# Feed-forward layers of a vision tower on 19 packs of up to 127 tokens, with three groups' columns carried in the others

## Chip, cores and metric

One Trainium2 chip, one core. The time is that of one launch in microseconds, taken on the device. All data is fp32.

## The reference, cut to what matters

64 images of 3 x 96 x 96 become 36 patch tokens each, plus a class token: 37 tokens of 192 numbers. Three layers follow, and nothing is shared between images but the weights.

```python
h = tok_ref(x, ...)                       # layer norm of 5-shift patches, then @ W
h = concat([cls_tok, h])                  # 37 tokens per image
h = h + attn_ref(layernorm(h))            # one head
z = layernorm(h); normed = ln(z, g1, b1)
# router: the 6 lowest scores of an image get 12-head attention, the others a mix
h_ = z + where(mask, attn_out, mix_out)
n2 = ln(h_, g2, b2)
out = h + h_ + gelu(n2 @ W1 + bf1) @ W2 + bf2      # W1 192 x 768, W2 768 x 192
```

The last line is the feed-forward layer. It treats each token by itself, so tokens of any images can share a matmul.

## The kernel before, in words

**Groups, units, tiles.** Three images are a group of `GT` = 111 tokens. There are 22 groups; group `ODD` = (3, 1, 2), the last, holds one image and is computed at full width. `TILES` (L33) lays them out as 4 tiles of 2 units, with 2 groups a unit in tile 0 and 3 in the others; a key `(i, u, g)` is tile, unit, group.

**Token packs.** The token layer (`patch`, L941 on PE) already works on 19 packs instead of 22 groups: `CARRIED` (L41) names three groups without a pack, whose tokens ride in `EXTRA` = 16 more rows of the others (127 rows). SP copies their results from `raw` to `moved` (L377), and `sums` and `token` on DVE read them there.

**Feed-forward.** For each unit `flip4` turns the normalised tokens into columns (PE transposes, then ACT L577 and DVE L846 copy them to `z2T`). `up` is six steps a unit: for each 128 of the 768 hidden numbers PE multiplies `w1` with all columns of the unit, 333 or 222, into one of two `spare` banks (L1103, L1104), and ACT writes Gelu to `gelu_t` (L584). `down` is one step a group: six matmuls with 111 columns of `gelu_t` as weights and `w2` as the moving side (L1115); DVE adds `base` (L853) and SP stores 111 rows (L392). An fp32 matmul shows as two instructions. `base` is `h + bf2 + hid`, written by POOL in `pick` (L455) and `flip4` (L471).

**Order.** All five engines walk one list of steps, `ORDERS` (L127): a prologue and four turns written out by hand. `prev_`, `old_`, `next_` and `after_` name the tile one or two back or ahead, so `prev_up.3` in turn 2 is tile 1. `TURN_0` belongs to tile 0. Each engine takes, in that order, the steps it has a function for, and waits at semaphores; nothing overtakes on an engine. A unit's own chain is patch, sums, token, norm1, flip1, uv, score, weigh, attend, norm2, flip2, project, router, rank, pool, pick, query, logits, shares, flip3, context, out, scatter, norm3, flip4, up, down. PE has little else to hide a wait of one unit than the steps of the other unit and the `patch`, `up` and `down` steps written between.

**Loads and stores.** SP issues all DMAs from one queue: weights first, then `x_col` of the next tile when `patch` has used the last (L380), `x_row` when `squares` has (L386), `moved`, and the stores. The square roots are `pow` on POOL (L429, L441), and POOL also scales the softmax of `shares` (L461). ACT needs one table for Exp (`score` L522, `project` L541, `logits` L562) and another for Gelu (L584); copies and squares run under either.

Of the kernel before, what the change touches and what calls it, by code (L numbers as in the profile page):

```python
# [75 lines left out]
for _name, _n in (("ident", 128), ("same", GT), ("before", GT), ("same_sel", SEL), ("slot_no", SEL), ("head_mask", HS),  # L76
# [19 lines left out]
    sums.0 prev_logits.1 prev_context.0 prev_shares.1 patch.3 prev_out.0 token.0 prev_flip3.1 squares.5 prev_scatter.0  # L96
    next_squares.0 patch.4 prev_context.1 prev_norm3.0 patch.5 prev_flip4.0 norm1.0 sums.1 prev_out.1 prev_up.0 flip1.0
    prev_scatter.1 prev_up.1 prev_up.2 prev_up.3 token.1 uv.0 prev_norm3.1 next_squares.1 prev_up.4 prev_flip4.1 prev_up.5
    norm1.1 next_squares.2 prev_up.6 flip1.1 score.0 uv.1 weigh.0 score.1 attend.0 prev_down.0 weigh.1 prev_up.7 norm2.0
    next_patch.0 flip2.0 next_squares.3 attend.1 norm2.1 next_squares.4 project.0 router.0 flip2.1 rank.0 prev_up.8  # L100
    prev_up.9 pool.0 project.1 router.1 next_squares.5 pick.0 rank.1 next_patch.1 query.0 pick.1 logits.0 pool.1 query.1
    shares.0 next_patch.2 logits.1 next_patch.3 flip3.0 prev_up.10 shares.1 context.0 prev_down.1 flip3.1 out.0 prev_up.11
    after_squares.0 after_squares.1
# [3 lines left out]
    sums.0 prev_scatter.0 prev_context.1 prev_norm3.0 old_down.2 token.0 old_down.3 prev_flip4.0 prev_out.1 norm1.0  # L107
    patch.4 prev_scatter.1 prev_up.0 prev_up.1 flip1.0 sums.1 prev_up.2 uv.0 prev_norm3.1 token.1 prev_flip4.1 score.0
    weigh.0 norm1.1 next_patch.0 prev_up.3 attend.0 flip1.1 prev_up.4 prev_up.5 next_squares.2 uv.1 prev_up.6 norm2.0
    score.1 weigh.1 flip2.0 prev_up.7 prev_down.0 attend.1 project.0 norm2.1 router.0 flip2.1 next_squares.3 rank.0 pool.0  # L110
# [7 lines left out]
    prev_flip4.0 norm1.0 old_down.3 prev_norm3.1 prev_up.0 flip1.0 sums.1 prev_up.1 prev_up.2 prev_up.3 token.1 uv.0
    prev_flip4.1 score.0 weigh.0 norm1.1 old_down.4 old_down.5 flip1.1 attend.0 uv.1 norm2.0 score.1 weigh.1 flip2.0
    prev_up.4 prev_up.5 attend.1 norm2.1 project.0 router.0 flip2.1 prev_up.6 rank.0 pool.0 project.1 pick.0 router.1  # L120
    rank.1 prev_up.7 query.0 pool.1 pick.1 prev_up.8 logits.0 query.1 prev_down.0 logits.1 shares.0 prev_down.1 shares.1
# [1138 lines left out]
```

## Time and profile before

| | |
|---|---|
| median of 3 runs | 359.36 us (357.83 to 359.41) |
| the profiled execution | 358.86 us |
| its span | 357.1 us |
| PE busy | 337.0 us, 94% |
| DVE, ACT, POOL busy | 60%, 49%, 20% |
| `down` on PE (L1115) | 264 instructions, 45.3 us |
| `up` on PE (L1103, L1104) | 192 instructions, 333 or 222 columns |
| `patch` on PE (L948) | 272 instructions, 47.6 us |
| the last store | 37 rows, 27.8 KB |

The span is that of the hardware profiler, from first to last instruction; the execution's own time is 1.8 us longer. PE is the engine of the matmuls, DVE the vector engine, ACT the one for functions and scaled copies, POOL the general one, SP the one that issues DMAs. Matmuls overlap in the pipeline, so the mean of one (326 ns for 192 columns) is about twice the time from one to the next.

### The profile page before, as it was taken

The page shows a single profiled execution, that of the slowest core. Times are in us where ns is not written, and L with a number is a line of the kernel's source. Part 1 is how long each engine was busy: PE and PEld are TensorE (multiplying, and loading weights), DVE is VectorE, ACT ScalarE, POOL GpSimd, SP SyncE. Part 2 cuts the span into 40 slices and gives each one's busy share as a digit, 9 for nine tenths or more (in the row PEclk, how much of TensorE's full clock was granted, in tenths as well). Part 3 has the DMA queues.
Part 4 walks back from the last instruction along what each step waited for, and adds up shares of the span by engine and source line. Part 5 has one row for each costly group of instructions (what it writes and reads, how often), then busy time and mean ns, then how long its engine had stood idle before and what let it go on. Part 6 is the DMA issues. An engine that isn't in the chain of part 4 may idle for free. (4 is left out here: it accounts for less than half of the span.)

```text
span 357.1 us, 6476 instructions
## 1 busy us (share of the span) xinstructions
PE 337.0 (94%) x1972; PEld 283.4 (79%) x1972; DVE 216.0 (60%) x780; ACT 173.6 (49%) x567; POOL 71.8 (20%) x80
## 2 busy tenths in 40 slices
PE   3699799998999999989999999999999999999996
PEld 3699668798888877989786867979688669988685
DVE  1451695668873664678964457688856566867101
ACT  2132423695467777354247774545243775631410
POOL 3000111222330114221331012421321122402200
PEclk9999999999999999999999999999999999999999
DMA  7999999848645000550410000000000000000001
GB/s 176 232 263 231 213 213 241 185 122 185 169 99 146 11 2 3 148 112 13 96 35 3 9 0 3 10 3 1 19 2 20 2 1 2 17 14 29 0 18 36
DMA packets 12913, 27.53 MB, mean 77 GB/s; under 512 B 951, under 2 KB 8621, under 8 KB 12519
## 3 DMA queue, kind: packets, MB, share of 16 engines
q1 hardware_dynamic: 12879, 27.12, 32.8%
q8 instruction: 16, 0.26, 0.3%
q14 instruction: 18, 0.15, 0.1%
HBM read 25.09 MB, written 1.82 MB: 75 GB/s over the span
## 5 line engine op out<-in xcount | busy, mean ns | idle before, releaser
L948 PE MATMUL ps<-w_eff,x_col 120*127 120x193 f32 x272 | 47.6, 328 | 0.1
L1115 PE MATMUL ps<-w,late 128*111 128x192 f32 x264 | 45.3, 326 | 0.0
L948 PEld LDWEIGHTS ps<-w_eff,x_col 120*127 120x127 f32 x272 | 44.4, 189 | 0.8 <-issue 0.4
L1115 PEld LDWEIGHTS ps<-w,late 128*111 128x111 f32 x264 | 42.7, 176 | 0.4
L498 ACT ACTIVATE x_row<-x_row 111x588 f32<-111x588 f32 (+1 forms) x88 | 34.0, 391 | 3.9 <-DMA x_row<-in_x_row_dram 3.9
L584 ACT ACTIVATE late<-ps 128x333 f32<-128x333 f32 (+1 forms) x48 | 20.2, 424 | 30.7 <-PE ps L1104 30.4
L1103 PE MATMUL ps<-z2T,w 97*128 97x333 f32 (+1 forms) x96 | 33.1, 426 | 0.3 <-DVE z2T L846 0.3
L1104 PE MATMUL ps<-z2T,w 96*128 96x333 f32 (+1 forms) x96 | 32.5, 420 | 0.0
L429 POOL TENSOR_TENSOR sc<-sc,cst 111x3 f32<-111x3 f32 (+1 forms) x16 | 13.1, 820 | 62.7 <-DVE sc L671 54.2
L888 PE MATMUL ps<-late,gb 120*111 120x192 f32 x68 | 15.9, 388 | 8.7 <-DMA late<-in_w_tok_dram 5.3
L441 POOL TENSOR_TENSOR sc<-sc,cst 111x6 f32<-111x6 f32 (+1 forms) x8 | 10.1, 1261 | 66.9 <-DVE sc L671 66.9
L1104 PEld LDWEIGHTS ps<-z2T,w 96*128 96x128 f32 x96 | 18.2, 190 | 6.6
L675 DVE TENSOR_SCALAR e<-h,mv,sc 111x192 f32<-111x192 f32 x44 | 16.3, 422 | 11.6 <-POOL sc L441 10.1
L447 POOL TENSOR_TENSOR tmp<-tmp,late 111x576 f32<-111x576 f32 (+1 forms) x8 | 9.7, 1213 | 62.4 <-DVE tmp L777 62.4
L888 PEld LDWEIGHTS ps<-late,gb 120*111 120x111 f32 x68 | 13.9, 216 | 9.4 <-issue 9.2
L562 ACT ACTIVATE probs<-ps,lsc 108x111 f32<-108x111 f32 x44 | 14.8, 361 | 11.3 <-DVE lsc L797 11.2
L481 ACT ACTIVATE uT<-ps 96x333 f32<-96x333 f32 (+1 forms) x32 | 12.7, 416 | 14.5 <-PE ps L962 12.4
L1103 PEld LDWEIGHTS ps<-z2T,w 97*128 97x128 f32 x96 | 16.2, 190 | 4.2 <-issue 0.6
L853 DVE TENSOR_TENSOR base<-ps,base 111x192 f32<-111x192 f32 x22 | 7.7, 353 | 19.5 <-PE ps L1115 17.7
L962 PE MATMUL ps<-eT,w_qk 96*96 96x333 f32 (+1 forms) x64 | 17.9, 422 | 1.3 <-DVE eT L702 1.3
L937 PE MATMUL ps<-cst,e 111*96 111x111 f32 x132 | 17.7, 259 | 0.8 <-DVE e L675 0.7
L604 DVE SCALAR_TENSOR_TENSOR w_eff<-late,gb,w_eff 120x192 f32<-120x192 f32 x26 | 10.7, 419 | 12.3 <-ACT w_eff L481 11.5
(139 smaller groups left out, 711.5 us busy)
## 6 DMA issues: line engine op xcount, KB each, us to landing
x_row<-in_x_row_dram SPq DMA_DIRECT2D x6, 1260.0 KB, 7.2
x_col<-in_x_col_dram SPq DMA_DIRECT2D x5, 952.5 KB, 8.7
x_col<-in_x_col_dram SPq DMA_DIRECT2D x3, 1428.8 KB, 22.7
late<-in_w_tok_dram SPq DMA_DIRECT2D x5, 450.0 KB, 11.2
out_dram<-base SPq DMA_DIRECT2D x21, 83.2 KB
x_row<-in_x_row_dram SPq DMA_DIRECT2D x2, 840.0 KB, 23.0
late<-in_w_tok_dram SPq DMA_DIRECT2D x2, 360.0 KB, 15.2
wz<-in_wz_dram SPq DMA_DIRECT2D x1, 673.8 KB, 19.8
```

Of the source, the lines that this page charges most:

```text
L429: g.tensor_tensor(dst[:, 0:n], src[:, 0:n], half[:, 0:n], ALU.pow).then_inc(s[ready], US)
L498: a_.activation(part, part, ACT.Square, scale=n ** 0.5, accum_out=sq[u][:, g, c:c + 1])\
L562: a_.activation(pr[u][:, k, :], bank(u, c)[0:HS, g * GT:(g + 1) * GT], ACT.Exp, bias=lsc[u][:, 1, k:k + 1], scale=DH ** -0.5, accum_out=ls ...
L584: a_.activation(gelu_t[u][:, m, 0:t.tok(u)], spare(m)[:, 0:t.tok(u)], ACT.Gelu).then_inc(s["gelu_done"], UP)
L675: v.tensor_scalar(e[u][:, g, :], src[u][:, g, :], mv[u][:, no, g, 0:1], sc[u][:, r, g:g + 1], ALU.subtract, ALU.mult).then_inc(s[name], t. ...
L888: norms = t.matmul(bank(0, 1)[0:GT, 0:D], beta[j][k].broadcast_to((KP, GT)), w_slot[j][k], start=(j == 0 and k == 0), stop=(j == CH - 1))
L937: last = t.transpose(bank(u, banks[c])[0:DH2, g * GT:(g + 1) * GT], src[u][:, g, c * DH2:(c + 1) * DH2], ident[0:GT, 0:GT])
L948: last = t.matmul(spare(k)[0:PP, 0:WCOL], x_col[u][:, j, g * PP:(g + 1) * PP], w_eff[:, j, :], start=(j == 0), stop=(j == CH - 1))
L962: last = t.matmul(bank(u, 2 - 2 * m)[0:DH2, 0:tile.tok(u)], w_qk[:, c, m * DH2:(m + 1) * DH2], eT[u][0:DH2, c, 0:tile.tok(u)], start=(c == ...
L1103: t.matmul(o, w1[:, 0, m * 128:(m + 1) * 128], z2T[u][:, 0, 0:tile.tok(u)], start=True, stop=False)
L1104: t.matmul(o, w1[0:DH2, 1, m * 128:(m + 1) * 128], z2T[u][0:DH2, 1, 0:tile.tok(u)], start=False, stop=True)\
L1115: last = t.matmul(spare(k)[0:GT, 0:D], gelu_t[u][:, m, g * GT:(g + 1) * GT], w2[:, m, :], start=(m == 0), stop=(m == FC - 1))
```

## The change

The feed-forward layer gets packs of its own. Groups (0,0,1), the one-image group, which moves to (1,1,2), and (2,0,2) have none; they are carried in 17 of the other 19, 16 tokens each. ACT and DVE copy such a group's columns to `z_held`, and POOL copies them from there into columns 111 to 126 of the packs of `z2T`. Its `h + bf2 + hid` is made in `base_held`, and SP copies it into rows 111 to 126 of `base`. `up` and `gelu_t` run over packs 127 columns apart, `down` has up to 127 tokens, and a carrying pack has two stores. The token layer's carried groups change to (1,1,2), (2,1,2) and (3,1,2), and all orders are new.

```diff
-CARRIED = {(2, 1, 2): 7, (3, 0, 2): 7, (3, 1, 2): 3}
+CARRIED = {(1, 1, 2): 3, (2, 1, 2): 7, (3, 1, 2): 7}
-ODD = (3, 1, 2)
+ODD = (1, 1, 2)
+FF_PACKS = [key for key in ((i, u, g) for i in range(NT) for u in range(len(TILES[i])) for g in range(TILES[i][u]))
+            if key not in ((0, 0, 1), ODD, (2, 0, 2))]
+FF_CARRIED = {(0, 0, 1): range(1, 8), ODD: (8, 9, 16), (2, 0, 2): (10, 11, 12, 13, 14, 15, 17)}
+FF_CARRY = {FF_PACKS[k]: (x, part) for x, packs in enumerate(FF_CARRIED.values()) for part, k in enumerate(packs)}
+EP = GT + EXTRA
+FT = GROUPS * EP
...
...
-    start.0 attn.0 squares.0 patch.0 bias.0 patch.1
+    start.0 bias.0 squares.0 squares.1 patch.0 attn.0
# TURN_0, whole
-    sums.0 token.0 squares.1 patch.2 norm1.0 squares.2 squares.3 patch.3 qk.0 flip1.0 sums.1 token.1 uv.0 score.0 rows.0
-    norm1.1 weigh.0 rows.1 rows.2 flip1.1 attend.0 rows.3 uv.1 norm2.0 score.1 flip2.0 weigh.1 next_patch.0 attend.1
-    norm2.1 project.0 router.0 flip2.1 rank.0 pool.0 next_squares.0 project.1 pick.0 router.1 next_squares.1
-    next_squares.2 rank.1 next_patch.1 query.0 pick.1 next_squares.3 logits.0 pool.1 next_squares.4 query.1 next_patch.2
-    shares.0 flip3.0
+    sums.0 token.0 patch.1 patch.2 squares.2 patch.3 norm1.0 squares.3 qk.0 flip1.0 sums.1 uv.0 token.1 score.0 norm1.1
+    weigh.0 rows.0 rows.1 flip1.1 attend.0 rows.2 uv.1 norm2.0 score.1 flip2.0 weigh.1 next_squares.0 rows.3
+    next_squares.1 attend.1 project.0 router.0 rank.0 next_squares.2 norm2.1 next_patch.0 flip2.1 pick.0 project.1
+    router.1 next_squares.3 rank.1 pool.0 next_squares.4 query.0 pool.1 next_patch.1 logits.0 pick.1 next_patch.2 shares.0
+    query.1 flip3.0
# TURN_1 (after), its start and end
+    sums.0 prev_logits.1 squares.5 prev_context.0 patch.3 prev_out.0 prev_shares.1 token.0 prev_flip3.1 next_squares.0
+    prev_scatter.0 next_squares.1 patch.4 prev_context.1 next_patch.0 prev_norm3.0 sums.1 prev_flip4.0 prev_out.1
+    prev_up.0 prev_up.1 norm1.0 flip1.0 prev_scatter.1 token.1 prev_up.2 prev_norm3.1 prev_up.3 uv.0 next_squares.2
+    score.0 prev_flip4.1 norm1.1 weigh.0 next_patch.1 flip1.1 attend.0 norm2.0 next_squares.3 uv.1 next_squares.4 score.1
...
+    project.1 router.1 pick.0 rank.1 prev_up.5 prev_up.6 pool.1 query.0 pick.1 prev_up.7 prev_up.8 query.1 logits.0
+    logits.1 shares.0
# TURN_2 (after), its start
+    sums.0 patch.3 patch.4 prev_flip3.0 old_up.9 prev_shares.1 prev_context.0 old_up.10 prev_flip3.1 next_patch.0 token.0
...
# TURN_3 (before), around the end of tile 2
-    prev_down.2 flip3.0 prev_up.9 flip3.1 context.0 prev_up.10 prev_up.11 context.1 out.0 prev_down.3 scatter.0
-    prev_down.4 norm3.0 out.1 prev_down.5 flip4.0 scatter.1 up.0 up.1 norm3.1 up.2 up.3 up.4 flip4.1 up.5 up.6 up.7 up.8
# TURN_3 (after), the same
+    prev_down.1 prev_up.10 shares.1 flip3.0 prev_up.11 flip3.1 context.0 prev_down.2 context.1 out.0 scatter.0 prev_down.3
+    norm3.0 out.1 prev_down.4 flip4.0 scatter.1 norm3.1 up.0 up.1 up.2 up.3 flip4.1 up.4 up.5 up.6 up.7 up.8 up.9 up.10
...
# SP
+            def scatter(t, u):
+                held = list(FF_CARRIED)
+                if t.i >= 2:
+                    sp.wait_ge(s[out_sem[t.i % 2]], sum(stored[t.i % 2:t.i:2]))
+                for g, (x, part) in enumerate(t.ff_carrying(u)):
+                    j, w, _ = held[x]
+                    Tile(sp, j).unit("base2", w)
+                    a, n = EXTRA * part, min(EXTRA, GT - EXTRA * part)
+                    sp.dma_start(base[t.i % 2][u][GT:GT + n, g, :], base_held[a:a + n, x, :]).then_inc(s[f"d_base{t.i}{u}"], 16)
# POOL, in flip4, ahead of the wait for z2_done
+                for p, y, part, c in t.ff_runs(u):
+                    j, w, _ = list(FF_CARRIED)[y]
+                    Tile(pool, j).unit("z2T_a", w)
+                    Tile(pool, j).unit("z2T_d", w)
+                    o = HELD * y + EXTRA * part
+                    g.tensor_copy(z2T[u][0:DH2].rearrange("p k (g t) -> p k g t", t=EP)[:, :, p:p + c, GT:],
+                                  z_held[:, :, o:o + c * EXTRA].rearrange("p k (g t) -> p k g t", t=EXTRA)).then_inc(s["z2T_x"], 1)
...
+                if k < n:
+                    y = base_held[:, x:x + 1, :]
+                    g.tensor_tensor(y, y, hid[u][:, k:n], ALU.add).then_inc(s["base2"], US // 2)
# DVE, down
+                if t.ff_carrying(u):
+                    dve.wait_ge(s[f"d_base{t.i}{u}"], 16 * len(t.ff_carrying(u)))
+                v.tensor_tensor(y, spare(k)[0:m, 0:D], y, ALU.add).then_inc(s["fin_done"], t.gs(u, g, t.ff(u)))
...
+                    if tile.ff_carrying(u):
+                        pe.wait_ge(s["z2T_x"], moves(pe, tile.i, u))
+                n = tile.ff_cols(u)
...
+                n = tile.ff_tokens(u, g)
                 for m in range(FC):
-                    last = t.matmul(spare(k)[0:GT, 0:D], gelu_t[u][:, m, g * GT:(g + 1) * GT], w2[:, m, :],
+                    last = t.matmul(spare(k)[0:n, 0:D], gelu_t[u][:, m, g * EP:g * EP + n], w2[:, m, :],
                                     start=(m == 0), stop=(m == FC - 1))
```

## Rows read from the trace of the kernel before

**Rows 1.** The page's first part: busy time, share of the span, instructions of each engine

```profile
PE 337.0 (94%) x1972; PEld 283.4 (79%) x1972; DVE 216.0 (60%) x780; ACT 173.6 (49%) x567; POOL 71.8 (20%) x80
```

**Rows 2.** Busy time by stage: stretch and length, engines, granted clock, DMA share, GB/s

```profile
0.00:38.90 38.90, 29.03 (x148) 27.81 (x148) 14.56 (x43) 11.10 (x37) 3.65 (x17) 1.00 0.99 227
...
38.90:353.80 314.90, 307.94 (x1824) 255.54 (x1824) 201.09 (x737) 162.49 (x531) 68.17 (x63) 1.00 0.25 59
```

**Rows 3.** Chain that ended last: start us, us, what

```profile
341.49 0.56 PE ps L1104 x2
...
342.05 11.72 PE ps L1115 x72
```

**Rows 4.** Groups by line and shape, PE: x count, busy us, mean ns, idle before

```profile
L948 PE MATMUL ps<-w_eff,x_col 120*127 120x193 f32 x272 | 47.6, 328 | 0.1
...
L1115 PE MATMUL ps<-w,late 128*111 128x192 f32 x264 | 45.3, 326 | 0.0
```

**Rows 5.** DMA issues, 80 to 100 us: KB each, us to landing

```profile
x_col<-in_x_col_dram SPq DMA_DIRECT2D x1, 1428.8 KB, 9.8
```

**Rows 6.** Timeline of PE, 38 to 42 us: start, us, what, idle before and releaser

```profile
38.93 1.54 PE L915 MATMUL ps<-w_attn 96*96 96x192 f32 x8 [1.20 <-DMA w_attn<-in_attn_dram]
...
40.90 0.46 PE L937 MATMUL ps<-cst,e 111*96 111x111 f32 x3 [0.25 <-DVE e L675]
```

**Rows 7.** DMA issues, 0 to 40 us: the two loads of tile 1, unit 0

```profile
x_col<-in_x_col_dram SPq DMA_DIRECT2D x1, 1428.8 KB, 22.7
...
x_row<-in_x_row_dram SPq DMA_DIRECT2D x1, 1260.0 KB, 26.7
```

**Rows 8.** Timeline, 55 to 58 us, PE and ACT: tile 0, behind `score.1`

```profile
55.36 0.71 PE L937 MATMUL ps<-cst,e 111*96 111x111 f32 x4
...
57.52 0.73 ACT L481 ACTIVATE tmp<-ps,sc 111x192 f32<-111x192 f32 x2
```

**Rows 9.** Timeline of PE, 183 to 189 us: tile 2, from the last of `score.0`

```profile
183.16 0.82 PE L970 MATMUL ps<-w_attn,eT 96*111 96x192 f32 x4
...
188.04 1.20 PE L991 MATMUL ps<-tmp,probs 111*111 111x192 f32 x6 [0.31 <-ACT tmp L481]
```

**Rows 10.** Timeline, 301 to 310 us, PE and POOL: tile 3, `logits.0` and `shares.0`

```profile
301.52 1.31 PE L1058 MATMUL ps<-uT,qblk 99*108 99x111 f32 x12
...
308.44 1.44 POOL L461 TENSOR_TENSOR probs<-probs,lsc 108x666 f32<-108x666 f32 x1 [3.95 <-DVE lsc L802]
```

**Rows 11.** Timeline, 318 to 320 us, PE and ACT: tile 3, `out.0`

```profile
318.46 0.49 PE L1084 MATMUL ps<-wo,ctxT 96*72 96x192 f32 x2
...
319.05 0.33 ACT L481 ACTIVATE ao<-ps 72x192 f32<-72x192 f32 x1 [1.32 <-PE ps L1084]
```

**Rows 12.** Timeline of PE: two of the stalls ahead of `context`

```profile
156.59 1.35 PE L1075 MATMUL ps<-prT,late 111*96 111x108 f32 x12 [0.90 <-ACT prT L481]
...
313.60 1.32 PE L1075 MATMUL ps<-prT,late 111*96 111x108 f32 x12 [0.47 <-DVE prT L813]
```

**Rows 13.** Timeline of PE, 65 us: the stall ahead of `pool.0` in tile 0

```profile
64.92 0.90 PE L1025 MATMUL ps<-tmp,cst 111*111 111x193 f32 x4 [0.36 <-ACT tmp L481]
```

**Rows 14.** Timeline of ACT, 203 to 205 us: a table load and what follows it

```profile
203.11 1.28 ACT L584 ACT_TABLE_LOAD   x1
...
204.40 0.45 ACT L584 ACTIVATE late<-ps 128x333 f32<-128x333 f32 x1
```

**Rows 15.** Groups by line and shape: DVE, and one of POOL

```profile
L807 DVE SCALAR_TENSOR_TENSOR hid<-tmp,mom,hid 111x192 f32<-111x192 f32 x22 | 16.2, 787 | 0.1
...
L692 DVE SCALAR_TENSOR_TENSOR h<-raw,mom,tmp 111x192 f32<-111x192 f32 x19 | 6.9, 413 | 0.0
...
L471 POOL TENSOR_TENSOR base<-base,hid 111x576 f32<-111x576 f32 x6 | 8.6, 1438 | 2.4 <-issue 2.4
```

**Rows 16.** Timeline, 77 to 82 us: `next_patch.2` on PE, the load behind it on SP

```profile
77.30 2.87 PE L948 MATMUL ps<-w_eff,x_col 120*127 120x193 f32 x16
...
81.53 0.56 SPq L335 DMA_DIRECT2D x_col<-in_x_col_dram  x1
```

More of the change, by code:

```diff
@@ L93 @@
 """
 TURN_1 = """
[L96 to L103, printed above, removed]
+    sums.0 prev_logits.1 squares.5 prev_context.0 patch.3 prev_out.0 prev_shares.1 token.0 prev_flip3.1 next_squares.0
@@ new lines @@
+    prev_scatter.0 next_squares.1 patch.4 prev_context.1 next_patch.0 prev_norm3.0 sums.1 prev_flip4.0 prev_out.1
+    prev_up.0 prev_up.1 norm1.0 flip1.0 prev_scatter.1 token.1 prev_up.2 prev_norm3.1 prev_up.3 uv.0 next_squares.2
+    score.0 prev_flip4.1 norm1.1 weigh.0 next_patch.1 flip1.1 attend.0 norm2.0 next_squares.3 uv.1 next_squares.4 score.1
+    weigh.1 flip2.0 next_squares.5 next_patch.2 attend.1 project.0 norm2.1 router.0 flip2.1 rank.0 prev_up.4 pool.0
+    project.1 router.1 pick.0 rank.1 prev_up.5 prev_up.6 pool.1 query.0 pick.1 prev_up.7 prev_up.8 query.1 logits.0
@@ L104 @@
+    logits.1 shares.0
 """
 TURN_2 = """
[L107 to L110, printed above, removed]
@@ L111 @@
-    project.1 router.1 rank.1 pick.0 pool.1 query.0 pick.1 prev_down.1 query.1 logits.0 logits.1 shares.0 next_patch.1
-    shares.1
+    sums.0 patch.3 patch.4 prev_flip3.0 old_up.9 prev_shares.1 prev_context.0 old_up.10 prev_flip3.1 next_patch.0 token.0
+    prev_out.0 prev_context.1 old_up.11 prev_scatter.0 old_down.0 prev_out.1 next_patch.1 prev_norm3.0 prev_flip4.0
+    norm1.0 prev_scatter.1 prev_up.0 sums.1 flip1.0 prev_norm3.1 token.1 prev_up.1 prev_up.2 uv.0 score.0 old_down.1
+    prev_flip4.1 weigh.0 norm1.1 old_down.2 flip1.1 attend.0 uv.1 norm2.0 score.1 weigh.1 flip2.0 prev_up.3 prev_up.4
@@ L113 @@
+    attend.1 norm2.1 project.0 router.0 flip2.1 prev_up.5 rank.0 next_squares.0 pool.0 project.1 pick.0 next_squares.1
+    router.1 next_squares.2 rank.1 prev_down.0 query.0 pick.1 logits.0 pool.1 next_patch.2 shares.0 next_squares.3 query.1
+    prev_down.1 flip3.0
 """
 TURN_3 = """
-    sums.0 patch.2 prev_flip3.0 old_up.8 prev_flip3.1 prev_context.0 old_up.9 prev_context.1 old_up.10 prev_out.0
-    squares.4 patch.3 token.0 prev_scatter.0 prev_out.1 prev_norm3.0 old_up.11 prev_scatter.1 old_down.2 squares.5
@@ L118 @@
[L118 to L121, printed above, removed]
-    prev_down.2 flip3.0 prev_up.9 flip3.1 context.0 prev_up.10 prev_up.11 context.1 out.0 prev_down.3 scatter.0
@@ L123 @@
-    prev_down.4 norm3.0 out.1 prev_down.5 flip4.0 scatter.1 up.0 up.1 norm3.1 up.2 up.3 up.4 flip4.1 up.5 up.6 up.7 up.8
-    up.9 up.10 up.11 down.0 down.1 down.2 down.3 down.4 down.5
+    sums.0 prev_logits.1 old_up.6 prev_context.0 token.0 patch.3 prev_out.0 old_down.2 squares.4 prev_shares.1 squares.5
+    prev_scatter.0 patch.4 old_up.7 prev_flip3.1 prev_norm3.0 old_up.8 sums.1 prev_context.1 prev_flip4.0 old_up.9 norm1.0
+    old_up.10 old_up.11 prev_out.1 flip1.0 prev_up.0 prev_up.1 prev_up.2 token.1 prev_up.3 prev_scatter.1 uv.0
@@ new lines @@
+    prev_norm3.1 score.0 prev_flip4.1 norm1.1 weigh.0 old_down.3 flip1.1 prev_up.4 attend.0 norm2.0 uv.1 score.1 weigh.1
+    old_down.4 flip2.0 prev_up.5 prev_up.6 attend.1 norm2.1 project.0 router.0 flip2.1 rank.0 prev_up.7 project.1 router.1
+    pick.0 rank.1 prev_up.8 pool.0 pick.1 query.0 pool.1 prev_up.9 logits.0 query.1 prev_down.0 logits.1 shares.0
+    prev_down.1 prev_up.10 shares.1 flip3.0 prev_up.11 flip3.1 context.0 prev_down.2 context.1 out.0 scatter.0 prev_down.3
+    norm3.0 out.1 prev_down.4 flip4.0 scatter.1 norm3.1 up.0 up.1 up.2 up.3 flip4.1 up.4 up.5 up.6 up.7 up.8 up.9 up.10
@@ L125 @@
+    up.11 down.0 down.1 down.2 down.3 down.4 down.5
 """
@@ L198, in vit_tower @@
         eT = per_unit("eT", [KM, 2, UT])
-        z2T = per_unit("z2T", [DH2 + 1, 2, UT])
+        z2T = per_unit("z2T", [DH2 + 1, 2, FT])
+        z_held = sb("z_held", [DH2, 2, len(FF_CARRIED) * HELD])
         prT = per_unit("prT", [GT, 2, GROUPS * HS])
@@ L289, in turns, with moves @@
                         do[name](t, k)
+        def moves(eng, i, u):
+            return sum(len(Tile(eng, j).ff_runs(w)) for j in range(i + 1) for w in range(UNITS) if (j, w) <= (i, u))
         def bank(u, k):
@@ L322, in vit_tower @@
         out_rows = out.rearrange("b n d -> (b n) d")
-        stored = [16 * sum(TILES[i]) for i in range(NT)]
+        stored = [16 * sum(1 + (key in FF_CARRY) for key in FF_PACKS if key[0] == i) for i in range(NT)]
         out_sem = ["out_even", "out_odd"]
@@ L419, in attn @@
                     fill(z2T[u][DH2:, 0, :], 1.0)
+                    if u == 0:
+                        fill(z_held[:], 0.0)
                     fill(zselT[u][DH2:, 0, :], 1.0)
@@ L583, in up @@
                     t.before("dn_mm", u)
-                a_.activation(gelu_t[u][:, m, 0:t.tok(u)], spare(m)[:, 0:t.tok(u)], ACT.Gelu).then_inc(s["gelu_done"], UP)
+                a_.activation(gelu_t[u][:, m, 0:t.ff_cols(u)], spare(m)[:, 0:t.ff_cols(u)], ACT.Gelu).then_inc(s["gelu_done"], UP)
             turns(act, dict(
```

111 lines of the change are left out of this document (78 added, 33 removed).

## The prediction, made before the changed kernel was run

> **What bounds the kernel now.** I read the busy times first, then the stages, then the chain that ended last, then single stretches. PE, the matrix engine, is busy 337.0 of 357.1 us [rows 1], so 20.1 us are idle. By stage [rows 2]: 9.9 us go before 38.9 us, while the 16 DMA engines are 0.99 busy with weights; 7.0 us go between 38.9 and 353.8 us, over 314.9 us of work; the last 3.3 us are the final add and the last store. The granted clock is 1.00 in both stages, the 2.4 GHz level, and nothing in the change makes PE idle longer than it does now, so I leave the clock alone. The chain ends in 72 matmul instructions of `down` back to back [rows 3]. PE work removed in the middle is therefore worth its full time as long as the idle 7.0 us do not grow, and whether they grow is set by the hand-written orders: each step of a unit waits for DVE, ACT or POOL, and only the other steps written between hide that wait.
>
> **The sum.** One execution took 358.86 us, with a span of 357.1; the median of the three runs is 359.36 (357.83 to 359.41), 0.5 above it. I sum against 358.86. A difference under 0.5% (1.8 us) can't be told from none.
>
> (1) `down` goes from 22 groups to 19 packs. A group is 6 matmuls of two instructions; 72 instructions take 11.72 us [rows 3], 0.163 each. 3 x 12 x 0.163 = **-5.86**.
>
> (2) `up` keeps its 96 matmuls and gets fewer columns. Seventeen packs carry 16 more, three groups of 111 go, and the last pack of a unit is cut to 111 where it carries nothing: 19 x 127 - 2 x 16 = 2381 instead of 2442. A pair over 333 columns takes 0.56 us [rows 3], 1.69 ns a column; 61 columns x 12 matmuls = **-1.24**.
>
> (3) The weights of `down` are 127 wide for the 17 carrying packs. `patch` is loaded 127 wide: 47.6/272 = 175 ns against 45.3/264 = 172 [rows 4], 0.8 of it for its extra column. Between 0 and 204 x 2.6 ns = 0.5; I take **+0.3**.
>
> (4) The last store grows from 37 rows to 111, since the one-image group moves from the end to tile 1: 55 KB more. At the 1428.8 KB in 9.8 us of [rows 5] that is 0.4; between 0 and 0.4, taken as **+0.3**.
>
> (5) Start. PE waits for `w_attn` until 38.93 and then 0.25 us for `e` [rows 6]. ACT now squares both groups of unit 0 before it evicts patches, so `sums.0` is free earlier, and only the 0.25 can go: **-0.25**. SP asks for the rows of tile 1, unit 0 before its columns. Those landed 22.7 us after their issue and the rows 26.7 [rows 7]; 1260 KB at 227 GB/s [rows 2] puts the columns up to 5.6 us later. `attend.1`, `project.0` and `rank.0` now stand ahead of their first use, `next_patch.0`, on PE, and are about as long. Between 0 and 5.6; I take 0, and 0.7 for the range.
>
> (6) Waits that lose cover; each is the time needed now, less the PE work written between.
> - Tile 0, `score.1` to `attend.1`. The next step starts at 55.36 and the first scaled copy is done at 57.52 + 0.37 = 57.89 [rows 8]: 2.5 needed. Now `next_patch.0` stood there; after it `flip2.0` and `rows.3` do, 8 instructions of about 0.2 us, 1.7. **+0.9**.
> - Tile 1, `score.0` to `attend.0`. The twin of tile 2 took 188.04 - 183.16 = 4.9 less 0.15 of overlap with 0.31 idle [rows 9], so 4.7 with a table load in it. The new fill is a value product, `flip4.1`, one `patch` and `flip1.1`, 0.65 + 0.4 + 2.65 + 0.55 = 4.2. **+0.5**.
> - Tile 1, `logits.0` to `flip3.0`. Logits end 1.3 after 301.52, POOL's shares at 308.44 + 1.44 [rows 10]: 7.0 needed with an exp table load. The fill is `logits.1` and two patches, 6.4. **+0.6**.
> - Tile 3, `out.0` to `scatter.0`. `down.3` stood between and nothing does now. PE ends about 318.8, the copy `ao` at 319.38 [rows 11], plus a handover: **+0.65**.
> - `flip3` to `context`. Here PE idles 0.90 and 0.47 and in two other places [rows 12]. The fill shrinks in tiles 1 and 2 to one short step, but the copies are no longer queued behind the exps. The two ends are 1.3 less and 1.7 more; nearest to the present, **0**.
> - Gone: 0.36 before `pool.0` of tile 0 [rows 13], since seven steps are put between, and the 0.31 of [rows 9]: **-0.67**.
>
> (7) At no cost: 8 POOL copies into `z2T`, two more adds in each of 3 units, 17 small DMAs `base_held` to `base`, a wait of DVE for them, and one more memset ahead of `pick`. POOL is 20% busy [rows 1], and its copy comes before its wait for `z2_done`, while DVE works on the norm. If that cover is gone, each copy adds its own length to `scatter` to `flip4`: nothing to 1.44 us by the largest add [rows 15]. On SP, `scatter` waits for `base2` of the carried group before its DMAs; queued behind are loads and stores. For `(0,0,1)` and `(2,0,2)` that wait is written some steps behind POOL's `flip4` of the group, for the one-image group a turn later. The DMAs land long before `down`.
>
> Sum: -5.86 - 1.24 + 0.3 + 0.3 - 0.25 + 0.9 + 0.5 + 0.6 + 0.65 - 0.67 = -4.8, so 358.86 - 4.8 = **354.1 us**.
>
> **A rule against the change.** The written order makes ACT alternate between Exp and Gelu 24 times instead of 22. A load takes 1.28 us, from 203.11, and the Gelu after it starts at 204.40 [rows 14]: no drain follows. Two more are 2.6 us on an engine busy 49%, and where they sit on a chain they are in (6). The Trainium skill (ScalarE: Activation LUTs, "What ACT_TABLE_LOAD costs") adds about 1.38 us of drain to the 1283 ns, 2.66 us a switch. By it the two would be 5.3 us of ACT time and the two chains in (6) with a load would each miss 1.4 us more, 356.9 in all. The row shows the opposite, so that course has no chance in what follows.
>
> **Rivals.**
> - *The cover holds everywhere*: the orders were laid out anew and some waits of mine vanish because an earlier stall gives slack. Then only (1) to (5) and the two waits gone count: -7.4, 351.5; with idle unchanged, 352.3. For it: 7.0 us idle in 315 now. Against: the fills above are short by count.
> - *POOL blocks DVE.* DVE's `hid` update takes 787 ns where the same form takes 413 [rows 15], while POOL's shares run. New POOL copies may do this to `norm3` and `flip4`: 8 copies x the 0.37 us between the two, 357.1. Against: no fill between `scatter` and `flip4` falls under today's smallest. The Trainium skill (SBUF: State Buffer, "Who interferes with whom") says the loser of the shared port blocks until the other's whole instruction ends; by it the price is that of whole copies.
> - *The gain goes into stalls*: idle grows by over 5 us through jams in DVE's order at the heads of the turns. 358.5, no change.
> - *Slower: the columns of tile 2 come late.* `next_patch.0` of tile 2 moves from the last third of the turn to just behind `context.1` of tile 0. The load is issued at 81.53, after `next_patch.2` ended near 80.1 [rows 16], and lands 9.8 us later [rows 5]: 11.2 us after it. The PE work then written between is about 11. PE waits in order, so all lateness counts. It decides from 6.6 us late on; at the 22.7 us of [rows 7] it would be 13 late, 367 us. Against: the queue is less full at 81 us than at 33.
> - *It doesn't do what it says*: fewer instructions would not show; a hundredth.
>
> **Chances.** My forecast 0.45; cover holds 0.30; POOL blocks DVE 0.10; gain into stalls 0.09; late columns 0.05; nothing changed 0.01. Faster by over 0.5% are the first three, 0.85; within it the fourth and the last, 0.10; slower 0.05. The range goes from 351.3, full gain with `context` improved, to 357.4: 354.1 with 1.7 at `context`, 0.7 of late columns and 0.9 of POOL.
>
> **What would show it.** `down` with 228 instructions instead of 264 and about 39.3 us busy; `up` still 192; PE busy near 330.2; between 38.9 us and the end of PE about 8.5 us idle, with 0.5 to 1 us ahead of `attend` in tiles 0 and 1 and ahead of `scatter.0` in tile 3; 24 table loads. I am wrong if PE waits for a DMA on `x_col`, if idle in the middle is over 12 us, or if `up` waits for POOL's copy.

## The result, and the profile after

The changed kernel took **354.78 us** (median of 4 runs, 354.05 to 355.62); the kernel before, run beside it, 359.14 (357.83 to 359.41). The ratio is 0.9886, 95% interval 0.9853 to 0.992: 1.1% faster, 4.4 us. The forecast was 354.1, range 351.3 to 357.4. The profiled execution is the slowest of the four: 355.62, span 353.5.

The page's first part, the stages, and the groups by shape (x count, busy us, mean ns, idle before):

```profile
PE 331.9 (94%) x1936; PEld 275.8 (78%) x1936; DVE 216.2 (61%) x780; ACT 175.2 (50%) x572; POOL 74.8 (21%) x95
```

```profile
0.00:40.40 40.40, 28.86 (x149) 27.80 (x149) 14.67 (x43) 11.50 (x40) 5.08 (x19) 0.92 0.99 218
40.40:350.10 309.70, 302.99 (x1788) 248.03 (x1788) 201.19 (x736) 163.69 (x534) 69.68 (x76) 1.00 0.27 61
```

```profile
L1213 PE MATMUL ps<-w,late 128*127 128x192 f32 x180 | 31.5, 328 | 0.0
L1213 PE MATMUL ps<-w,late 128*111 128x192 f32 x24 | 4.2, 326 | 0.0
L1213 PE MATMUL ps<-w,late 128*126 128x192 f32 x24 | 4.2, 326 | 0.0
```

Against [rows 1, 2]: 36 PE instructions fewer. From PE's wait for `w_attn` to its end, the middle stage took 314.9 us and now takes 309.7, **5.2 less**, where the sum had 5.1. PE's busy time in it fell by 4.95 (307.94 to 302.99), and its idle time went from 7.0 to 6.7 us. The profiled execution gives 1.5 of it back at the start, where `w_attn` is waited for until 40.40 instead of 38.93, at a granted clock of 0.92 instead of 1.00. `down` (`L1213`) has 228 instructions and 39.9 us, against 45.3 in [rows 4].

Three stretches of PE's timeline, in tiles 0, 1 and 3 (start, us, what, idle before and releaser), and the end of the chain:

```profile
58.33 0.87 PE L1085 MATMUL ps<-tmp,probs 111*111 111x192 f32 x4 [0.87 <-ACT tmp L563]
59.60 0.87 PE L1097 MATMUL ps<-wz,eT 97*111 97x386 f32 x2 [0.39 <-DVE w L720]
...
111.81 1.20 PE L1085 MATMUL ps<-tmp,probs 111*111 111x192 f32 x6 [0.90 <-ACT tmp L563]
...
315.35 1.20 PE L1184 MATMUL ps<-ao,pickT 72*111 72x192 f32 x6 [0.57 <-ACT ao L563]
```

```profile
338.32 11.72 PE ps L1213 x72
```

`L1085` is `attend`, `L1097` `project`, `L1184` `scatter`. The three stalls that the sum put at 0.9, 0.5 and 0.65 are there, at 0.87, 0.90 and 0.57; the 0.39 at `project` was not foreseen. The last 72 instructions are as long as in [rows 3], wide weights and all.

### The profile page after: what moved, and what is told of

It is laid out like the page before. It is cut to its first block and busy times, and to the rows that moved or that the text cites. A ratio compares the mean times of both kernels' runs of the same rounds, so it can differ in the third digit from the quotient of the medians.

```text
span 353.5 us, 6489 instructions
## 1 busy us (share of the span) xinstructions
PE 331.9 (94%) x1936; PEld 275.8 (78%) x1936; DVE 216.2 (61%) x780; ACT 175.2 (50%) x572; POOL 74.8 (21%) x95
## 5 line engine op out<-in xcount | busy, mean ns | idle before, releaser
L1213 PE MATMUL ps<-w,late 128*127 128x192 f32 (+2 forms) x228 | 39.7, 327 | 0.0
L1213 PEld LDWEIGHTS ps<-w,late 128*127 128x127 f32 (+2 forms) x228 | 37.0, 187 | 0.5 <-ACT late L670 0.2
L1200 PE MATMUL ps<-z2T,w 97*128 97x254 f32 (+3 forms) x96 | 32.7, 422 | 0.4 <-issue 0.2
L670 ACT ACTIVATE late<-ps 128x254 f32<-128x254 f32 (+3 forms) x48 | 19.7, 418 | 25.5 <-PE ps L1201 25.4
L1201 PE MATMUL ps<-z2T,w 96*128 96x254 f32 (+3 forms) x96 | 32.1, 415 | 0.0
L511 POOL TENSOR_TENSOR tmp<-tmp,late 111x576 f32<-111x576 f32 (+1 forms) x8 | 9.7, 1211 | 64.9 <-DVE tmp L863 64.9
L761 DVE TENSOR_SCALAR e<-h,mv,sc 111x192 f32<-111x192 f32 x44 | 15.0, 392 | 11.7 <-POOL sc L505 10.3
L947 DVE TENSOR_TENSOR base<-ps,base 127x192 f32<-127x192 f32 (+2 forms) x19 | 6.7, 355 | 20.6 <-PE ps L1213 19.8
L1097 PE MATMUL ps<-wz,eT 97*111 97x386 f32 x44 | 18.0, 489 | 0.4 <-DVE w L720 0.4
## 6 DMA issues: line engine op xcount, KB each, us to landing
x_col<-in_x_col_dram SPq DMA_DIRECT2D x3, 1428.8 KB, 13.8
```

Of the source, the lines that this page charges most:

```text
L670: a_.activation(gelu_t[u][:, m, 0:t.ff_cols(u)], spare(m)[:, 0:t.ff_cols(u)], ACT.Gelu).then_inc(s["gelu_done"], UP)
L761: v.tensor_scalar(e[u][:, g, :], src[u][:, g, :], mv[u][:, no, g, 0:1], sc[u][:, r, g:g + 1], ALU.subtract, ALU.mult).then_inc(s[name], t. ...
L1097: t.matmul(o, eT[u][0:DH2 + 1, 0, g * GT:(g + 1) * GT], wz[:, 0, 0:ZC], start=True, stop=False)
L1200: t.matmul(o, w1[:, 0, m * 128:(m + 1) * 128], z2T[u][:, 0, 0:n], start=True, stop=False)
L1201: t.matmul(o, w1[0:DH2, 1, m * 128:(m + 1) * 128], z2T[u][0:DH2, 1, 0:n], start=False, stop=True)\
L1213: last = t.matmul(spare(k)[0:n, 0:D], gelu_t[u][:, m, g * EP:g * EP + n], w2[:, m, :], start=(m == 0), stop=(m == FC - 1))
```

## The experiments

The edits are against the changed kernel, where nothing else is said.

**1. The new orders without the packs.** All 22 groups are separate again, with `down` steps added to the new orders.

```diff
-FF_CARRIED = {(0, 0, 1): range(1, 8), ODD: (8, 9, 16), (2, 0, 2): (10, 11, 12, 13, 14, 15, 17)}
+FF_CARRIED = {}
-EP = GT + EXTRA
+EP = GT
...
-    ... prev_scatter.0 old_down.0 prev_out.1 ...
+    ... prev_scatter.0 old_down.0 old_down.1 prev_out.1 ...
```

> The changed kernel with its own orders and token packs, but the feed-forward layer back on 22 groups (three down steps put back behind their neighbours, nothing held, no copies). If the gain is the matrix work taken out, this is slower than the changed kernel by 5.9 (36 down instructions) + 1.2 (61 columns x 12) = about 7 us, less 1 to 2 us of waits that the three extra down steps cover: 360 to 362. If the gain came from the new orders and the packs only paid for themselves, it stays within 2 us of 354.8. PE busy about 7 us above the changed kernel's in the first case.

359.98 (358.91 to 361.09), ratio 1.0015, interval 0.9987 to 1.0043. The orders by themselves gain nothing; the packs are worth 5.2 us in them. Its stage from PE's wait for `w_attn` to PE's end:

```profile
38.50:354.20 315.70, 308.74 (x1826) 255.73 (x1824) 200.70 (x736) 164.69 (x533) 67.90 (x63) 1.00 0.25 59
```

That is 0.8 us more than before, with 0.8 more busy time on PE, and 6.0 more than with the packs.

**2. The packs without the orders.** The kernel before with two of the three groups carried, 20 packs, and its own lists less the two `down` steps.

```diff
+FF_CARRIED = {(0, 0, 1): range(1, 8), (2, 0, 2): (11, 12, 13, 14, 15, 16, 17)}
-    ... shares.1 context.0 prev_down.1 flip3.1 out.0 prev_up.11
+    ... shares.1 context.0 flip3.1 out.0 prev_up.11
```

> The kernel before with its own orders and token packs, and two of the three groups, (0,0,1) and (2,0,2), carried in the feed-forward layer; their down steps are left out of the order and nothing else is moved. Matrix work: 24 down instructions less, -3.9, and 34 columns more, +0.7: -3.2. If the waits of a unit are hidden only by what is written between, the missing steps uncover 1 to 2 us of them and it gains 1 to 2 us (357 to 358). If the cover is ample it gains the full 3.2 (356).

**367.92** (366.22 to 370.42), ratio 1.0241, interval 1.0194 to 1.0289: 9 us slower than before with 24 PE instructions fewer, and 10 to 12 above what was expected. The stages of turn 1's end (length, PE busy, the other engines, granted clock, DMA share, GB/s) and PE's timeline there:

```profile
155.00:160.00 5.00, 2.42 (x20) 2.00 (x20) 4.51 (x7) 2.94 (x7) 1.44 (x1) 1.00 0.71 129
160.00:165.00 5.00, 5.00 (x20) 4.47 (x20) 2.10 (x11) 2.90 (x13) 0.86 (x1) 0.56 0.00 0
```

```profile
159.83 0.55 PE L1177 MATMUL ps<-wo,ctxT 97*72 97x192 f32 x2 [1.79 <-DVE ctxT L911]
...
173.95 4.53 PE L1042 MATMUL ps<-w_eff,x_col 120*127 120x193 f32 x16 [1.81 <-DVE base L947]
```

Where `down.1` stood PE waits for `ctxT`. Then the granted clock is 0.56, close to the lower level of 1.2 GHz, and the next steps take longer. A `patch` waits 1.81 us for a `down` eviction and takes 4.53 us where it took 2.87 in [rows 16].

**3. Work put back where `down.1` stood.** Experiment 2 with six matmuls in its place, whose result nothing reads.

```diff
-    ... shares.1 context.0 flip3.1 out.0 prev_up.11
+    ... shares.1 context.0 idle.1 flip3.1 out.0 prev_up.11
...
+            def idle(tile, k):
+                pe.wait_ge(*evicted[k % 2])
+                for _ in range(FC):
+                    t.matmul(spare(k)[0:GT, 0:D], same, add_rows, start=True, stop=True)
```

> The old-order kernel with two groups carried (367.9 us) and six idle matmuls put where down.1 stood in turn 1, behind context.0 of tile 1: their result is used by nothing. It had two waits of 0.8 and 1.8 us there, and then the granted clock was 0.56 and 0.75 in the next ten us. Theory: the idle PE lowered the clock, and the halved clock, not the waits, makes most of the 9 us. With the useless work back the waits shrink, the clock stays at 1.00 and the kernel is FASTER by 5 to 8 us, 360 to 363. Rival: the missing cover itself costs the 9 us; then 2 us more of work change nothing or add up to 2 us.

366.46 (364.58 to 368.86), ratio 1.0191, interval 1.0129 to 1.0254. In the profiled execution the granted clock is 1.00 in every 5 us from 155 to 180. Still only 1.5 us are back by the medians, of the 5 to 8 expected, and 3.6 between the profiled executions (368.15 and 364.58, mean granted clock 0.985 and 0.999). So the lowered clock was not most of the 9 us. PE and, below it, DVE in the profile:

```profile
172.15 2.86 PE L1042 MATMUL ps<-w_eff,x_col 120*127 120x193 f32 x16 [3.03 <-DVE base L947]
```

```profile
167.67 0.36 DVE L947 TENSOR_TENSOR base<-ps,base 127x192 f32<-127x192 f32 x1
...
171.64 0.36 DVE L947 TENSOR_TENSOR base<-ps,base 127x192 f32<-127x192 f32 x1
```

`down.1` and `down.2` are next to each other on PE, but on DVE `token.0` stands between their evictions, 4 us of work. `patch.4` waits for the second. In the kernel before it needed only the first: a step `k` writes the spare bank `k % 2`, and with one pack fewer the numbers moved by one, so the banks changed places.

**4. The banks turned back.** Experiment 3 with

```diff
+        def down_bank(tile, k):
+            return k + 1 if tile.i == 0 and k > 0 else k
...
-                spare_free(k, "fin_done", tile.upto(u, g, tile.ff(u)))
+                spare_free(down_bank(tile, k), "fin_done", tile.upto(u, g, tile.ff(u)))
...
```

The matmuls of `down` and DVE's add take the same bank.

> The kernel before with 20 packs and the stand-in matmuls of turn 1 (366.46), and in tile 0 the down steps behind the first write to the other spare bank (k + 1 in place of k), so that down.1 and down.2 have the banks that the old down.2 and down.3 had. Theory (one pack fewer turns the two banks round, and patch.4 of turn 2 then wants the bank whose eviction stands behind token.0 and norm1.0 in VectorE's list: it waited 3.03 us there): patch.4 starts without that wait and the time falls by 2.5 to 3.5 us, 363.0 to 364.0; the waits at the POOL and ScalarE steps of the later tiles (1.3 and 1.2 us, twice 0.8) stay. Rival (the wait is VectorE's queue as a whole and not the bank): 365.5 to 366.8.

363.74 (361.87 to 364.77), ratio 1.0128, interval 1.0081 to 1.0174: 2.7 less, though the intervals of experiments 3 and 4 overlap. PE's timeline:

```profile
170.05 2.79 PE L1045 MATMUL ps<-w_eff,x_col 120*127 120x193 f32 x16
```

No wait is left ahead of it, so the bank was the cause of that one. From `context.0` of tile 1 to the first `up` behind `patch.4` PE takes 17.0 us (157.20 to 174.18), against 19.7 in experiment 3 (156.08 to 175.82). PE's largest waits in the same kernel behind those of its start (us in total, times, longest):

```profile
PE ps L1163 <- POOL probs L532: 2.3, 3, 1.2
PE ps L1045 <- DMA x_col<-in_x_col_dram: 1.8, 2, 1.3
PE ps L1088 <- ACT tmp L566: 1.8, 2, 1.6
PE ps L1172 <- DVE prT L902: 1.0, 3, 0.5
PE ps L1172 <- ACT prT L566: 0.8, 1, 0.8
```

`L1163`, `L1088` and `L1172` are `flip3`, `attend` and `context`. In the kernel before the first two waited 1.1 and 0.3 us in all, and `context` 2.2. Of the 1.8 for columns 1.3 lie in the start. How the last 5 us above the kernel before divide among them wasn't tried.

**5. `next_patch.0` back ahead of `attend.1` in tile 0.**

```diff
-    next_squares.1 attend.1 project.0 router.0 rank.0 next_squares.2 norm2.1 next_patch.0 flip2.1 ...
+    next_squares.1 next_patch.0 attend.1 project.0 router.0 rank.0 next_squares.2 norm2.1 flip2.1 ...
```

> The changed kernel with next_patch.0 of turn 0 put back between rows.3 and attend.1, where it stood before. My theory: the 0.9 us wait ahead of attend.1 goes, but x_col of tile 1 lands some 5 us later than before, since the rows are asked for first, so PE waits 3 to 5 us for that DMA at the patch: 357 to 359. The rival (the load is early enough): PE does not wait for it and the kernel gains about 0.9: 354.

365.23 (363.74 to 368.32), ratio 1.0177, interval 1.0118 to 1.0237: 10 us above the changed kernel where 2 to 4 were expected. PE's timeline:

```profile
61.47 5.27 PE L1042 MATMUL ps<-w_eff,x_col 120*127 120x193 f32 x16 [5.17 <-DMA x_col<-in_x_col_dram]
...
74.67 0.84 PE L1031 MATMUL ps<-cst,e 111*96 111x111 f32 x4 [2.41 <-DVE e L761]
```

The columns are late by 5.17 us, the upper end of step (5). The `patch` behind the wait takes 2.4 more than in [rows 16], at a granted clock of 0.50 between 60 and 65 us, and `flip2.1`, which has lost that `patch` as cover, waits 2.41. So the rows-first loading costs nothing only because `next_patch.0` was moved behind three steps.

**6. No Gelu.** `Copy` in its place: the Gelu is left out, so no table changes hands after the first Exp.

```diff
-                a_.activation(gelu_t[u][:, m, 0:t.ff_cols(u)], spare(m)[:, 0:t.ff_cols(u)], ACT.Gelu).then_inc(s["gelu_done"], UP)
+                a_.activation(gelu_t[u][:, m, 0:t.ff_cols(u)], spare(m)[:, 0:t.ff_cols(u)], ACT.Copy).then_inc(s["gelu_done"], UP)
```

> The changed kernel with Copy in place of Gelu, so the result leaves the Gelu out; all but one or two of the 24 table loads go, and each activation takes the same time. If a load costs its 1.28 us and only where it sits in a chain (ahead of attend.0 in tile 1), the kernel gains 0.9 to 1.5 us: 353.3 to 354. If each switch also drained the engine for 1.38 us, more waits would hang on it and it would gain 3 us or more.

350.67 (349.97 to 350.99), ratio 0.9759, interval 0.972 to 0.9797: 4.1 us less, where about 1 was expected. ScalarE's busy time went from 175.2 to 147.0 us. Shorter activations have no part in it; the 48 of `up`, after and here:

```profile
L670 ACT ACTIVATE late<-ps 128x254 f32<-128x254 f32 (+3 forms) x48 | 19.7, 418 | 25.5 <-PE ps L1201 25.4
```

```profile
L670 ACT ACTIVATE late<-ps 128x254 f32<-128x254 f32 (+3 forms) x48 | 20.0, 420 | 33.2 <-PE ps L1201 33.1
```

What goes is 23 loads of 1.28 us. This kernel doesn't compute the layer; the next one does.

**7. The Exp's table loaded while ScalarE waits.** A one-element exponential ahead of the wait, in the six places where the Exp of `score` or `logits` follows a Gelu; the output is the same.

```diff
             def score(t, u):
+                if (t.i, u) in ((1, 0), (2, 0), (3, 0), (3, 1)):
+                    a_.activation(scratch[:, 0:1], one[0:1], ACT.Exp)
                 t.unit("s_nb", u)
...
```

> The changed kernel with a one-element Exp on ACT ahead of its wait in score of (1,0), (2,0), (3,0), (3,1) and in logits of (1,0), (3,0), so that the table load runs while ACT waits for DVE and not behind it. If the load in the chain is what PE waits for at attend.0 of tile 1 (0.90 us) and at flip3.0, context.0 of tile 1 and attend.0 of tile 2, those shrink by up to 1.28 us each and the kernel gains 2 to 3 us: 352 to 353. If the 4.1 us that Copy in place of Gelu gave came from something else in ACT's time, it gains under 1.

**350.57** (350.32 to 351.37), ratio 0.9748, interval 0.9703 to 0.9794: as fast as without the Gelu, 4.2 us less than the changed kernel where 2 to 3 were expected. Step by step against the profile of after, from `w_attn` on, PE is ahead by 1.1 us more at `attend.0` of tile 1, 0.8 between `flip3` and `context` there, 0.9 at `flip1` and `attend.0` of tile 2, and 0.4 in tile 3, with smaller steps 3.5 together. Experiment 6 gains the same at the same places. The other 1.6 of that profile lie ahead of `w_attn`, where no edit is.

**8. The same for the Gelu, and `project` waiting for its own factors.** Experiment 7, a one-element Gelu at the twelve places where its table is due, and `project` waiting for the two factors of `wz` instead of all four.

```diff
...
-                    pe.wait_ge(s["factors_done"], 4)
+                    pe.wait_ge(s["factors_done"], 2)
...
```

> The kernel with the early exponentials (350.57), with two more edits: a one-element Gelu ahead of ScalarE's wait at the twelve places where the Gelu's table load is due, and the first project waiting for the two parts of wz alone (factors_done 2), the first up for the parts of w1 (factors_done 4). Theory (a load that runs while ScalarE waits is free): the project wait at the factors, 0.4 us there, goes; a Gelu's load delays only the freeing of a spare bank, which shows as 0.1 to 0.3 us at some of the twelve places, so 0.3 to 1.5 us less, 349.0 to 350.3. Rival (up's bank has one more in front of it, so its load was hidden anyway): only the 0.4 us, or nothing, 350.1 to 350.7.

350.88 (350.62 to 352.79), ratio 0.9772, interval 0.9735 to 0.9808: the same as 7. The 0.4 us at `project` is gone from PE's waits, and the time is not less. No cost of a Gelu's load can be seen here.

**9. The early exponentials in the kernel before,** at its five places of that kind.

```diff
...
+                if (t.i, u) in ((1, 0), (2, 0), (2, 1), (3, 0)):
+                    a_.activation(scratch[:, 0:1], one[0:1], ACT.Exp)
...
```

> The kernel before with the same one-element exponential ahead of ScalarE's wait at the five places where an exponential of score or logits follows a Gelu. Theory (the six loads that PE waits out behind ups cost the changed kernel 4.2 us, because the change put ups directly before its scores): the kernel before has fewer such places with short cover, so it gains 1 to 2 us, 357 to 358. Rival (a load in front of a score costs in any order): it gains as much as the changed kernel, 4 us, 355. In the first case the change is worth 7 us once the loads are out of the way, in the second 4.3.

358.31 (356.75 to 362.66), ratio 0.9993, interval 0.9957 to 1.0029: 0.5 us by the medians, which can't be told from none. Its profile is 1.5 us shorter from `w_attn` on than that of before, within the 1 to 2 expected. Against this kernel, experiment 7 is 7.7 us faster by the medians and 7.0 from `w_attn` on (309.6 for 316.6), where the change by itself gives 4.4 and 5.1. So 2 to 3.3 us of the change's worth had gone into table loads. Whether the packs or the new orders put them in PE's way isn't shown: no run has the new orders and the early exponentials without the packs.

**10. POOL's copies four times,** the three more into scratch.

```diff
+                    for r in range(3):
+                        g.tensor_copy(z_extra[...], z_held[...]).then_inc(s["extra"], 1)
```

> The changed kernel with each of POOL's eight copies of held columns made four times, the three more into a scratch buffer that nothing reads: 24 more copies of 206 to 262 ns, 5.6 us of POOL. Theory (POOL is busy 21% and no up waits for the copy): 354.3 to 355.3, as the changed kernel. Rival of the prediction (POOL's copies block DVE or are waited for): each further copy delays the chain behind it, 1.5 to 4 us more, 356.3 to 359.

354.05 (353.3 to 354.89), ratio 0.9849, interval 0.981 to 0.9888: no slower. The 0.7 us that it is faster by the medians can't be told from none, since the interval overlaps that of the changed kernel. In step order PE gains 0.8 us on the profile of after at `attend.0` of tile 1 and 0.9 up to that of tile 2, and loses 0.6 again in tile 3. DVE and POOL ahead of the first, in the changed kernel:

```profile
107.38 1.02 DVE L796 TENSOR_SCALAR sc<-sc 111x3 f32<-111x3 f32 x1
```

```profile
107.19 0.23 POOL L545 COPY z2T<-z_held 96x64 f32<-96x64 f32 x1
107.38 0.99 POOL L550 TENSOR_TENSOR base<-base,hid 111x384 f32<-111x384 f32 x1
```

and in this one:

```profile
105.98 0.82 POOL L548 COPY z_extra<-z_held 96x64 f32<-96x64 f32 x3
106.17 0.17 DVE L803 TENSOR_SCALAR sc<-sc 111x3 f32<-111x3 f32 x1
...
107.14 0.99 POOL L557 TENSOR_TENSOR base<-base,hid 111x384 f32<-111x384 f32 x1
```

Three numbers a partition take DVE 1.02 us when they start with POOL's large add, and end with it (108.40 and 108.37); with the add pushed back by the extra copies they take 0.17. ScalarE waits for exactly these, with its table load behind. The longer time now falls on the three operations on `e` behind (`L768`), 1.93 us instead of 0.94, and the exponentials of `score` don't wait for those. In tile 2 of the changed kernel the same operation took 1.57 beside POOL's adds of 0.99 and 0.59. The kernel before has three operations of this size that take 0.78 to 0.92 us, at another step (its `L739`), and each ends within 0.04 us of a POOL operation of 0.93 to 1.27 us that began before it; so this isn't new with the change, only its place is. The Trainium skill (SBUF: State Buffer, "Who interferes with whom") says that the loser of the shared port blocks until the other's instruction ends; by these rows, the trace agrees.

**11. `w_attn` loaded one transfer earlier,** ahead of tile 0's second rows.

```diff
-            load_rows(0, 1)
             ...
+            load_rows(0, 1)
```

> The changed kernel with the load of w_attn issued ahead of the second row load, not behind it. PE's wait of 1.2 us at 39 us goes. The row load of unit 1 lands about 2 us later, so sums.1 and norm1.1 move by as much, and flip1.1 has little slack: a new wait of 0 to 1 us there. Net 0 to 1.2 us faster, 353.6 to 354.8. If the start is bound by DVE and POOL rather than by this load, no gain.

356.88 (355.51 to 360.63), ratio 0.9943, interval 0.9909 to 0.9977: 2.1 us slower than the changed kernel, against an expected gain. The wait for `w_attn` went, and in its place PE waited 1.1 for columns and 1.7 instead of 0.6 for `eT`:

```profile
42.52 1.78 PE L1056 MATMUL ps<-eT,w_qk 96*96 96x222 f32 x8 [1.70 <-ACT eT L563]
44.10 2.77 PE L1064 MATMUL ps<-w_attn,eT 96*111 96x192 f32 x8
```

The granted clock is 0.91 and 0.75 in the two stretches of 5 us from 40 to 50, where the changed kernel has 1.00, and the eight instructions of `L1064` take 2.77 us where they took 1.46. The waits at `attend`, 1.8 in all, are those of the changed kernel (1.9).

**12. PE kept busy while it waits for its first columns,** by ten matmuls that nothing reads.

```diff
+                        for _ in range(FILL):
+                            t.matmul(bank(1, 1)[0:GT, 0:D], beta[0][0].broadcast_to((KP, GT)), w_slot[0][0], start=True, stop=True)
```

> The changed kernel with ten more matmuls (20 instructions, results unused, 3.3 us at full clock) on PE while it waits for the first x_col, between 9 and 13 us. Theory: PE's idle stretch there is what sends the granted clock to the lower level for some 7 us in some executions (0.71 and 0.61 in the profiled one); with PE busy the clock stays at 1.00 in every execution, the mean falls by about 0.5 to 1.3 us and the spread narrows: 353.5 to 354.3. Rival: the clock at the start is not PE's doing; the clock is still below 1.00 in about half of the executions and the time does not move.

357.05 (353.96 to 357.75), ratio 0.9919, interval 0.9887 to 0.9952: 2.3 us slower, again where a gain was expected. Stages in that kernel, the granted clock third from the right:

```profile
25.00:30.00 5.00, 5.00 (x32) 4.86 (x30) 0.00 (x0) 3.38 (x18) 0.00 (x0) 1.00 1.09 233
30.00:35.00 5.00, 0.92 (x4) 0.75 (x3) 3.16 (x13) 0.27 (x2) 0.72 (x1) 0.86 1.09 226
35.00:40.00 5.00, 5.00 (x17) 5.00 (x17) 1.54 (x7) 0.13 (x1) 0.70 (x1) 0.50 1.02 219
```

PE does the early work sooner and then waits 4.1 us for the second columns; the clock falls there instead. The two of its twelve executions with a mean granted clock of 1.00 took 353.96 and 354.08 us, no longer than the changed kernel; the others, at 0.988 to 0.995, took 355.94 to 357.75. The start is set by the DMAs, and PE's slack only moves about in it.

## Why the prediction was right, and where it was not

The time was right to 0.7 us, and the course was the forecast's in kind: the packs take matrix work off PE, and the new orders give part of it back. But both parts were smaller than in the sum, and that they cancel is luck. From the wait for `w_attn` to PE's end the kernel before took 314.9 us, the new orders alone 315.7 (experiment 1), and the orders with the packs 309.7. So the packs gave 6.0 for the 6.8 of (1) to (3), and the orders cost 0.8 for the 1.7 of (5) and (6).

Nor did the cost come as idle time of PE. About 8.5 us of it were forecast for this stretch and 6.7 came, less than before; PE's busy time is 331.9 us where 330.2 was forecast. `down` and `up` fell by 6.3 and PE's busy time by 4.95, so its other work grew by 1.3. Part of this is waiting that the profile counts as busy, in `flip1.1` of tile 2, after and in experiment 7:

```profile
186.21 1.23 PE L1031 MATMUL ps<-cst,e 111*96 111x111 f32 x6 [0.27 <-DVE e L761]
```

```profile
182.14 0.73 PE L1036 MATMUL ps<-cst,e 111*96 111x111 f32 x6
```

The same six matmuls take 0.5 us longer when their input comes one by one. How the rest of the 1.3 divides isn't shown.

- **(1) to (3), right, 0.5 high.** `down` 45.3 to 39.9 us, -5.4 for -5.86 + 0.3. `up` -0.9 for -1.24: summed over its groups in the profile it went from 65.8 to 64.9. The wide weights cost next to nothing: the last 72 take 11.72 as before.
- **(4)** The end behind PE grew from 3.3 to 3.4, 0.1 for 0.3.
- **(5)** The 0.25 went: the wait for `e` is gone, and from the start of `w_attn`'s matmuls to those of `uv` PE takes 2.53 us instead of 3.02. The profiled start is 1.5 longer, but experiments 7, 8 and 10, with the same PE work up to there, have `w_attn` at 38.7 to 39.2, and experiments 1, 5 and 6 at 38.5 to 39.3. That is the scatter of a start bound by DMAs, not the change. The columns came late as bounded (27.5 us to landing for 22.7 in [rows 7]; they were there at 62.5, and `next_patch.0` starts at 64.19), and the moved `patch` hid it; experiment 5 shows the bill without the move.
- **(6), the sizes by place right three times.** 0.87, 0.90, 0.57 for 0.9, 0.5, 0.65. But at tile 1's `attend.0` POOL and DVE have a part in the stall that my count had not seen: it goes with the early table load (experiment 7) and all but 0.05 of it with POOL's add pushed back (experiment 10). `flip3.0` of tile 1 has no stall of its own; the early load regains 0.8 around it. Left out were tile 2's `flip1` to `attend.0`, 0.9, which I had counted as gone, `project`'s 0.39, and 0.7 ahead of `logits`, where nothing was before. `context` paid for them: its stalls fell from 2.2 to 0.7, 1.5 less, where I took 0 between -1.3 and +1.7. The waits for `eT` (1.3 to 0.6) and at `flip3` (1.1 to 0.5) fell too.
- **(7), wrong in part.** The copies cost nothing by their length or number, and no `up` waited for one. They move POOL's adds, though, and by experiment 10 it matters beside which DVE operation an add falls: 0.8 us at one place in the traces, nothing certain in the medians. That is the mechanism of the rival "POOL blocks DVE", a tenth of the chance, but through an add and at `score`, not through the copies at `norm3` and `flip4`. Its price, 0.37 us a copy, came from a mean of 787 ns over operations of 371 to 1454; the copies themselves take 206 to 262 ns.
- **The table loads.** In the changed kernel a load starts at 108.48, takes 1.28, and the exponential starts at 109.78: no drain, as [rows 14] had it. But I priced the loads only on two chains. The six early exponentials regain 3.5 us. What I called "two more are 2.6 us on an engine busy 49%" should have been read load by load: which stand between a DVE result and the step that PE waits for.
- **The clock.** "I leave the clock alone" held for the middle stage of the changed kernel, 1.00 as a mean. It was missing as a price in what I expected of experiments 2, 5, 11 and 12, where a wait was followed by steps at a lowered clock; in experiment 3 a wait of 3.03 us was not.
- **Late columns of tile 2** did not come: 1428.8 KB landed in 10.2 us and PE never waited for them.
- **The range.** Its lower end, 351.3, isn't what its words add up to: the full gain of 7.4 with 1.3 less at `context` is 350.2. The time lies inside either way.
- **What the forecast did not say at all** is how much of the gain the new orders carry. Two thirds of the packing, in the old lists, cost 9 us, some 3 of them through the turned bank; orders alone give 0. I had summed removed work and lost cover as separate terms, and they are only that where somebody has found new cover.

## What to carry to other kernels

Where engines run lists written by hand, count removed work at its length only if each wait that it covered finds other cover; count also the buffers that turn with a step's number. A function-table load that comes after a wait can be pulled ahead of it with a one-element activation, for some 3.5 us here. Ahead of the step that a busy engine waits for, look for small DVE operations that are longer than their size explains, and for the large POOL operation that starts beside them. And a stall can hide in busy time: compare the length of one step with that of its twins.
